# Last down units of the first block by token tile, with the norms and turns of the projections between them, and the low-rank term in padding rows

### What is the reference?

```python
def _L0_ffn_ref(x1, ...):                      # D, H, R = 1024, 2752, 16
    w_up = dequant_nf4(w_up_codes, w_up_absmax, (H, D)).T
    y1 = x1 @ w_up + b_up + x1 @ w_up_lora_a @ w_up_lora_b
    x2 = jax.nn.relu(y1)
    w_down = dequant_nf4(w_down_codes, w_down_absmax, (D, H)).T
    return x2 @ w_down + b_down + x2 @ w_down_lora_a @ w_down_lora_b

x = x + 0.5 * _L0_ffn_ref(_layernorm(x), ...)
x = x + _L0_attn_ref(_layernorm(x), wq, wk, wv, wo)   # rope, top-k of key chunks, softmax
x = x + 0.5 * _L0_ffn_ref(_layernorm(x), ...)
```

### What was edited?

The last three down units of the first block run token tile by token tile. The turns of tiles 0 and 1 stand behind the down products of tiles 1 and 2, that of tile 2 behind tile 3, that of tile 3 behind the first set of projection products. VectorE takes output, moments, inverse root and norm one tile at a time. The low parts of the first four projection weights move from VectorE to GpSimd, the fillers are gone, stores and loads are interleaved on the queue, and buffers are placed so that this is free of overlap. In both blocks the low-rank term lies in the last 32 padding rows of the hidden tile and of the last down unit of each half; its own products are gone.

```diff
@@ TensorE, first block
+            def down_tile(n, t):
+                h, q = split_unit(n)
+                w = [part(n, hl).rearrange("p (j c) -> p j c", j=2) for hl in range(2)]
+                for jj in range(2):
+                    j = 2 * q + jj
+                    for hi, wi in ((0, 0), (0, 1), (1, 0)):
+                        ins = pe.matmul(ps[:, OUT_BANKS[h][t], :], ht[:, hi, j, t * P:(t + 1) * P], w[wi][:, jj, :],
+                                        start=(j == 0 and hi == 0 and wi == 0), stop=(j == HT - 1 and hi == 1))
+                if t == TM - 1:
+                    ins.then_inc(s_use, 1)
+                elif n in LAST:
+                    ins.then_inc(s_out, 1)
...
-                        pe.matmul(out, ha[:, t * P:(t + 1) * P], dnb[:, h * HALF:(h + 1) * HALF], start=False, stop=True).then_inc(s_out, 1)
+                    down_tile(n, t)
+
+            def last_downs(first):
+
+                for t in range(TM):
+                    for n in range(first, UNITS):
+                        if t == 0:
+                            pe.wait_ge(s_lo, n + 1)
+                        down_tile(n, t)
+                    if t == 1:
+                        pe.wait_ge(s_y, TM)
+                        qkv.x_turn(pe, 0)
+                    if t == 2:
+                        qkv.x_turn(pe, 1)
+                pe.wait_ge(s_y, TM + 2)
+                qkv.x_turn(pe, 2)
...
-            for n in range(UP_UNITS + INNER_LAG, UNITS):
+            for n in range(UP_UNITS + INNER_LAG, UNITS - TOGETHER):
                 down(n)
+            last_downs(UNITS - TOGETHER)
@@ TensorE, projection
-        after_low(pe, 1)
-        pe.wait_ge(s_stored, 16 * NT)
-        keep_busy(14)
-        for t in range(2):
-            x_turn(t)
         for i in range(len(ITEMS)):
 
             pe.wait_ge(s_lo, 2 * ITEMS[i][0] + 2)
             products(i)
-            if i + 2 < NT:
-                x_turn(i + 2)
+            if i == 0:
+                x_turn(pe, 3)
             if i:
                 q_turn(pe, i - 1)
@@ VectorE, first block
-            qkv.first_low(dve)
...
-            finish(0)
-            finish(1)
-            qkv.spread(dve, 0, 2)
-            finish(2)
-            qkv.invert(dve, seq, 0, 2)
-            qkv.norm(dve, 0)
-            qkv.norm(dve, 1)
-            finish(3)
-            qkv.spread(dve, 2, 4)
-            qkv.x_lo(dve, 0)
-            qkv.invert(dve, seq, 2, 4)
-            qkv.norm(dve, 2)
-            qkv.x_lo(dve, 1)
-            qkv.norm(dve, 3)
+                qkv.spread(dve, t)
+            for t in range(TM):
+                finish(t)
+                if t:
+                    qkv.x_lo(dve, t - 1)
+                qkv.invert(dve, seq, t)
+                qkv.norm(dve, t)
             qkv.vector(dve)
@@ VectorE, value(n): the low-rank rows go into the last unit of each half
+                if n in LAST:
+
+                    h = LAST.index(n)
+                    dve.wait_ge(s_lora[3], 16)
+                    dve.scalar_tensor_tensor(out=w[:, 0, :], in0=w[:, 0, :], scalar=LEVEL, in1=a[:, 0, :], op0=ALU.add, op1=ALU.mult)
+                    dve.scalar_tensor_tensor(out=w[0:PAD.start, 1, :], in0=w[0:PAD.start, 1, :], scalar=LEVEL, in1=a[0:PAD.start, 1, :],
+                                             op0=ALU.add, op1=ALU.mult)
+                    dve.tensor_copy(w[PAD, 1, :], dnb[:, h * HALF:(h + 1) * HALF]).then_inc(s_value, 1)
@@ ScalarE, projection
-        for c in range(PER):
-            w_hi(c)
-        deviation(0, 2)
+        deviation(0)
+        w_hi(0)
+        w_hi(1)
         x_hi(0)
-        deviation(2, 4)
+        deviation(1)
+        w_hi(2)
+        w_hi(3)
         x_hi(1)
+        deviation(2)
         x_hi(2)
-        v_out(0)
+        deviation(3)
         w_hi(PER)
         x_hi(3)
+        v_out(0)
@@ GpSimd
-            pool.wait_ge(s_out, 2 * TM)
+            qkv.first_low(pool)
+            output_done(pool, 1, TM - 1)
@@ queue of stores and loads
             qkv.load_first(sp)
-            store_y(1)
-            qkv.load_rest(sp)
+            store_y(1, (0, 1))
+            qkv.load_rope(sp)
+            qkv.load_piece(sp, 4)
+            store_y(1, (2,))
+            qkv.load_piece(sp, 5)
+            store_y(1, (3,))
+            qkv.load_rest(sp, 6)
```

More of the change, by code:

```diff
@@ L115 @@
 QkvTiles = namedtuple("QkvTiles", "qa ka va consts wt rope straight crossed qs xt wnat xn")
-Projection = namedtuple("Projection", "load_first load_rest gpsimd scalar moments first_low spread invert norm x_lo vector tensor "
+Projection = namedtuple("Projection", "load_first load_piece load_rope load_rest first_low gpsimd scalar moments spread invert norm x_lo vector x_turn tensor "
                                        "wt1_read xt_read last_low last_turn turns_read first_placed all_placed")
@@ L125, in qkv_tiles @@
     NT = SEQ // P
+    with ExitStack() as under:
+        m = Space(nc, under, "qkv")
+        m.sb("under_x", [P, NT * D])
+        xt_first = m.sb("xt_first", [P, 2, 2, DK, P], F32R)
     with ExitStack() as under:
@@ L137, in qkv_tiles @@
         qs = m.sb("qs", [P, 2, 2, COLS], F32R)
-        m.sb("under_hidden", [P, 312])
-        xt = m.sb("xt", [P, NT, 2, DK, P], F32R)
+        m.sb("under_hidden", [P, 312 + 2 * 2 * D])
+        xt_last = m.sb("xt", [P, 2, 2, DK, P], F32R)
         wt0 = m.sb("wt0", [P, 2, DK, COLS], F32R)
@@ L223, in load_first, with load_rope, load_rest @@
             load_piece(sp, c)
-    def load_rest(sp):
+    def load_rope(sp):
         sp.dma_start(rope[:], d["rope"].rearrange("(t p) r -> p t r", p=P)).then_inc(s_rope, 16)
-        for c in range(PER, PIECES):
+    def load_rest(sp, first):
+        for c in range(first, PIECES):
             load_piece(sp, c)
@@ L358, in moments, with first_low, spread, invert @@
             seq.link(dve.bn_aggr(out=mv[:, t, :], in_=stats[:, t, :, :]))
-    def first_low(dve):
+    def first_low(pool):
         for c in range(PER):
[L362 to L366, removed]
+            pool.wait_ge(s_whi, c + 1)
+            pool.tensor_tensor(weights(c)[1], wnat[:, c % WB, :, :], weights(c)[0].bitcast(F32), ALU.subtract).then_inc(s_wlo_first, 1)
+    def spread(dve, t):
+        if t == 0:
             dve.wait_ge(s_warm, 1)
[L368 to L372, removed]
+        dve.tensor_scalar(var[:, t:t + 1], mv[:, t, 1:2], EPS, None, ALU.add).then_inc(s_var, 1)
+    def invert(dve, seq, t):
+        dve.wait_ge(s_sd, t + 1)
+        inverse_root(dve, seq.link, rstd[:, t:t + 1], var[:, t:t + 1], tmp[:, t:t + 1])
     def norm(dve, t):
@@ L416, in vector @@
         rotate(0)
-        x_lo(dve, 2)
+        x_lo(dve, 3)
         rotate(1)
-        x_lo(dve, 3)
         q_lo(dve, 0)
@@ L437, in last_turn, with x_turn @@
         q_turn(pe, len(ITEMS) - 1)
-    def tensor(pe):
[L440 to L448, removed]
+    def x_turn(pe, t):
+        pe.wait_ge(s_xn, t + 1)
+        for half in range(2):
+            if t == 3:
+                pe.wait_ge(s_lo, 2 * 2 + half + 1)
+            for k in range(4):
+                kk = half * 4 + k
+                ins = pe.transpose(ps[:, PT[t][half], k * P:(k + 1) * P], xn[:, XN[t], kk * P:(kk + 1) * P], ident[:])
+            ins.then_inc(s_pt, 1)
+    def tensor(pe):
         def products(i):
@@ L459, in products @@
                 for j, (xi, wi) in enumerate(((0, 0), (0, 1), (1, 0))):
-                    ins = pe.matmul(ps[:, PQ[i % RING], :], xt[:, t, xi, k, :], wt[turn % 2][:, wi, k, :],
+                    ins = pe.matmul(ps[:, PQ[i % RING], :], xt[t][:, xi, k, :], wt[turn % 2][:, wi, k, :],
                                     start=(k == 0 and j == 0), stop=(k == DK - 1 and j == 2))
             ins.then_inc(s_mm, 1)
-        def keep_busy(times):
-            for _ in range(times):
-                pe.matmul(ps[:, PQ[0], :], wt[0][:, 0, 0, 0:P], wt[0][:, 0, 0, :], start=True, stop=True)
-        after_low(pe, 1)
-        pe.wait_ge(s_stored, 16 * NT)
-        keep_busy(14)
-        for t in range(2):
-            x_turn(t)
         for i in range(len(ITEMS)):
@@ L476, in tensor @@
             products(i)
-            if i + 2 < NT:
-                x_turn(i + 2)
+            if i == 0:
+                x_turn(pe, 3)
             if i:
                 q_turn(pe, i - 1)
-    return Projection(load_first, load_rest, gpsimd, scalar, moments, first_low, spread, invert, norm, x_lo, vector, tensor,
+    return Projection(load_first, load_piece, load_rope, load_rest, first_low, gpsimd, scalar, moments, spread, invert, norm, x_lo, vector, x_turn, tensor,
                       wt1_read, xt_read, last_low, last_turn, turns_read, first_placed, all_placed)
@@ L523, in ffn_first @@
         at = [sum(sizes[:i]) for i in range(len(sizes) + 1)]
-        x, upb_raw, dnb_raw, upa_raw, dna_raw = [early[:, at[i]:at[i + 1]] for i in range(len(sizes))]
+        x, upb_raw, upa_raw, dna_raw = [early[:, at[i]:at[i + 1]] for i in range(len(sizes))]
```

(117 more changed lines are left out.)

51 lines of the change are left out of this document (17 added, 34 removed).

### What did one profiled run look like?

How to read it: one execution, slowest core, us unless ns; L and a number is a source line. 1 busy time by engine, 2 the same in 40 slices (tenths; PEclk the granted TensorE clock), 3 DMA queues, 4 the chain that set the end, 5 groups by cost and what they waited for, 6 DMA issues and landing times.

```text
span 647.9 us, 8580 instructions; the slowest of 8 cores (641.0 to 647.9 us)
## 1 busy us (share of the span) xinstructions
PE 594.1 (92%) x3277; PEld 464.9 (72%) x3277; DVE 496.9 (77%) x837; ACT 422.0 (65%) x437; POOL 97.4 (15%) x101
## 2 busy tenths in 40 slices
PE   0498999999999999999797949999999899999997
PEld 0366778787878888888685835455467899997886
DVE  5989999999996899976745899889657666555442
ACT  6669998998984999972167855666751444444330
POOL 0000000000000000000148744557640000000000
PEclk9788989999999999999898976999999999999999
DMA  8962444444448655445414130112052554445531
GB/s 250 319 237 98 163 166 191 162 167 190 163 165 289 210 195 197 165 175 162 170 42 122 49 129 19 49 34 67 34 166 72 178 180 163 163 164 166 192 130 65
DMA packets 31017, 97.51 MB, mean 150 GB/s; under 512 B 4176, under 2 KB 5328, under 8 KB 30624
## 3 DMA queue, kind: packets, MB, share of 16 engines
q1 hardware_dynamic: 30560, 96.40, 43.3%
q0 software_dynamic: 416, 0.56, 0.3%
HBM read 70.73 MB, written 26.21 MB: 150 GB/s over the span
## 4 chain that ended last, share of the span: by engine, by line
PE 63%; ACT 20%; DVE 11%; DMA 3%; issue 2%; POOL 0%; SPq 0%; DVEq 0%; ACTq 0%
ACT f_wf L702 16%; PE f_ps L982 16%; PE f_ps L1316 10%; PE f_ps L1341 10%; PE f_ps L460 5%; PE at_po L1730 4%; PE at_psc L1744 3%; PE at_pst L1710 3%; PE f_ps L1013 3%; PE at_psc L1687 2%; DVE at_cm L1599 2%; DMA qkv_wnat<-w_qkv 2%; ACT qkv_qa L323 1%; DMA f_wf<-codes 1%; PE f_ps L970 1%
## 5 line engine op out<-in xcount | busy, mean ns | idle before, releaser
L702 ACT ACTIVATE f_wf<-f_wf 128x2048 f32<-128x2048 f32 (+1 forms) x144 | 244.4, 1763 | 16.5 <-DVE f_wf L824 15.5
L982 PE MATMUL f_ps<-f_xt,f_hilo 128*128 128x512 f32 x528 | 132.3, 409 | 3.0 <-DVE f_hilo L847 3.0
L982 PEld LDWEIGHTS f_ps<-f_xt,f_hilo 128*128 128x128 f32 x528 | 105.9, 201 | 28.0 <-DVE f_hilo L847 3.4
L1013 PE MATMUL f_ps<-f_hilo,f_ht 128*128 128x512 f32 x528 | 121.7, 389 | 0.0
L1013 PEld LDWEIGHTS f_ps<-f_hilo,f_ht 128*128 128x128 f32 x528 | 99.2, 188 | 21.3
L1176 DVE TENSOR_TENSOR f_hilo<-f_wf,f_hilo 128x1024 fp32r<-128x1024 f32 x44 | 53.9, 1225 | 41.5 <-ACT f_hilo L1265 41.4
L1265 ACT ACTIVATE f_hilo<-f_wf 128x1024 fp32r<-128x1024 f32 x44 | 46.4, 1055 | 33.7 <-PE f_ps L1341 31.8
L1316 PE MATMUL f_ps<-f_xt,f_hilo 128*128 128x256 f32 x528 | 66.6, 282 | 0.0
L1316 PEld LDWEIGHTS f_ps<-f_xt,f_hilo 128*128 128x128 f32 x528 | 64.7, 188 | 0.2
L1341 PE MATMUL f_ps<-f_hilo,f_ht 128*128 128x512 f32 x264 | 62.4, 395 | 0.0
L1341 PEld LDWEIGHTS f_ps<-f_hilo,f_ht 128*128 128x128 f32 x264 | 49.2, 188 | 11.8
(11 more groups left out here) (174 smaller groups left out, 782.8 us busy)
## 6 DMA issues: line engine op xcount, KB each, us to landing
f_wf<-codes SPq DMA_DIRECT2D x44, 512.0 KB, 4.7
weights<-f_wf SPq DMA_DIRECT2D x44, 512.0 KB, 2.6
f_wf<-weights SPq DMA_DIRECT2D x44, 512.0 KB, 3.4
qkv_wnat<-w_qkv SPq DMA_DIRECT2D x12, 512.0 KB, 5.3
at_wnat<-w_o SPq DMA_DIRECT2D x8, 512.0 KB, 3.4
f_under_h<-x SPq DMA_DIRECT2D x4, 512.0 KB, 8.6
f_under_x<-x SPq DMA_DIRECT2D x1, 2048.0 KB, 12.5
x<-f_under_x SPq DMA_DIRECT2D x8, 256.0 KB, 3.4
```

What stands on the lines that cost most here:

```text
L702: act.activation(chunk(i), chunk(i), ACT.Prelu, scale=scale, bias=bias, alpha=alpha).then_inc(s_chain, 1)
L982: pe.matmul(out, w[wi][:, k, :], xt[:, xi, k, :], start=(k == 0 and wi == 0 and xi == 0), stop=False)
L1013: ins = pe.matmul(out, ht[:, hi, j, t * P:(t + 1) * P], w[wi][:, jj, :], start=(j == 0 and hi == 0 and wi == 0), stop=False)
```

### How long did it take before?

| | |
|---|---|
| median of 3 runs | 645.14 us (644.84 to 645.27) |
| profiled execution | 649.71 us |
| its span, slowest core (core 6) | 647.9 us |
| spans of the 8 cores | 641.0 to 647.9 us |
| PE busy | 594.1 us (92%) |
| DVE busy | 496.9 us (77%) |
| ACT busy | 422.0 us (65%) |
| POOL busy | 97.4 us (15%) |

### Faster or slower?

Run time went down by 1.1%.

The kernel takes 638.42 us (median of 4 runs, 637.68 to 639.45) where the kernel before takes 645.2 us (median of 4, 644.84 to 645.5): ratio 0.9886, with a 95% interval of 0.9856 to 0.9916. The profiled execution took 637.84 us, its slowest core (core 4) spanned 636.1 us, the eight cores 634.4 to 636.1 us. The kernel is 1.1% faster; the difference is small, but no run after is as long as any run before.

What follows compares the result with a forecast made beforehand. TensorE was taken to bound the first block's down product near its end, with a 10.0 us hole behind it from serial VectorE work. Terms 7 + 0.7 + 0.5 less 1 gave about 7 us: 638 us, range 634.5 to 642.

Steps and rivals of the forecast that it cites:

- 7 us earlier projection: Between first block's down product and projection: the 10.0 us hole mostly fills, so the projection starts about 7 us earlier.
- 0.7 us of clock: First set of 24 projection products: without the hole, 0.7 of its 6.42 us at a lowered clock comes back.
- 0.5 us in the second block: Second block: four low-rank products dropped, at most 0.9 us, entered in the sum as 0.5.
- 1 us given back: Later projection stages: they lean on GpSimd and transfers and may return 1 us or so.
- GpSimd's low parts: First projection weights: 2.40 us each, done near 309.5 us before needed, but holding back the fourth weight load and a split.
- about 1.5: Between the down tiles: waits for the norm of tile 0 and for tile 2 add about 1.5 us.
- strongest rival: Down tiles and projection: norm waits, slow GpSimd low parts behind transfers, TensorE stalls, clock falls; 647 us; slower given 0.04.
- four at the end of the first block: End of first block's down product: four low-rank products are gone, 0.9 us.

### Why was the prediction right in its total and wrong in its largest term?

The forecast was 638 us (634.5 to 642) as the sum of 7 us earlier projection, 0.7 us of clock, 0.5 us in the second block, and 1 us given back. The kernel took 638.42 us against 645.2. That the total came out is luck: the largest term came to a third of its size, and others made up for it.

- **What the change won, and by what (the main cause).** About half of the 6.8 us is the low-rank term: with its padding rows alone the kernel took 641.40 us against 644.77 for the kernel before beside it, 3.4 us less. The rest, 3.0 us (641.40 to 638.42), is what the tile order leaves after its costs. With the low parts of the first projection weights on VectorE, the last three units tile by tile instead of unit by unit take the kernel from 644.18 to 635.57 us, 8.6 us. But the unit-by-unit kernel of that pair is a poor one: the norms one by one, the missing fillers and the new order of loads and low parts make it 2.8 us slower than the padding rows alone. Against those (641.40 us) the gain is 5.8 us. The change pays 2.85 us of it back, because it also moved those low parts to GpSimd (638.42 with them there, 635.57 with them on VectorE).

- **The projection begins 7 us earlier: wrong in size.** From the first down product to the first projection product the median core took 133.05 us before and 130.8 after, 2.25 us less. The step that failed was that GpSimd's low parts, 2.40 us each, would be done before they are needed and cost little: a later weight load and a split behind it. They took 2.47 us each, and held VectorE up meanwhile. On the slowest core a norm took 0.81 us alone, and 2.92 and 2.80 us beside them; a step of the inverse root on 128 x 1 numbers 2.12 instead of 0.16. TensorE waited 2.65 and 2.53 us for these norms, and its granted clock fell: 0.76 on average from 304 to 311 us, where 18 down products took 5.68 us. With the low parts on VectorE the same waits were 0.54 and 1.65 us, the clock was 1.00 from 294 to 308 us on the same core, 18 products took 4.36 us, and the distance fell to 128.0 us on the median core, 5.05 us less than before. The remaining 2 us of the 7 are mostly other waits: one of 0.4 us for the last unit's split, and in all 2.86 us for norms where about 1.5 had been put in.

- **This was the strongest rival, in part.** The forecast named slow low parts on GpSimd, stalls between the tiles and a fallen clock as the way to end at 647 us. The stalls came, but by another mechanism than transfers behind GpSimd: VectorE's own instructions waited. The load of the fourth weight piece did come late (ScalarE waited 3.55 us for it on one core), but on all eight cores the split behind it had to wait for TensorE's turn after that, by 1.2 to 5.1 us, so the load was not what stalled it. The Trainium skill, page "SBUF — State Buffer", section "Who interferes with whom", says that VectorE and GpSimd exclude each other on a shared pair of ports when VectorE is in a two-port mode, which a scaling can enter, and the one that came second waits for the whole instruction of the other; and that a VectorE instruction with two SBUF inputs contends with a GpSimd instruction that reads SBUF. The trace agrees for the forms in the stretch: the norm, a scaling with one large SBUF input (2.92 us for 0.81), and the 128 x 1 product of two SBUF operands (2.12 for 0.16) were held, while the 128 x 1 scaling just before it (0.15), the outputs (0.68) and the splits from PSUM (0.69) were not. The norm's recorded start stands 0.02 us before that of the subtraction that held it (291.48 and 291.50 us), so recorded starts this close do not tell which of the two was first.

- **0.7 us of clock in the first projection set: right, and a little short.** It took 6.42 us on the core that the forecast read, 6.49 to 7.04 on the four undisturbed cores of a second profile of the kernel before, and 5.70 to 5.74 on every core after. The whole projection shrank from 55.0 to 53.2 us; the other 0.9 us is no gain but a move: before, the turns of the third and fourth tile stood behind the first and second set, and now that of the third stands ahead of the projection. From the third set on it takes 41.3 us before (core 2) and after (core 4).

- **Low-rank products: right in kind, short in size.** The forecast counted four at the end of the first block (0.9 us, a part of the 7) and 0.5 us in the second. Eight are gone in the first block, and with the padding rows alone its down product was 1.8 us shorter, of which 1.35 us reached the projection. The second block from its first down product to the end took 67.05 us before and 65.7 after, 1.35 us less: four products of 0.23 us, and the output of token tile 0 now runs beside the products of tile 1 (0.69 us each; before, both outputs followed the last product as one stretch of 1.29 us).

- **1 us given back later: wrong.** The later projection stages lean on GpSimd, but no more than before: TensorE waits 3.9 us there for a low part of GpSimd's in both kernels (3.90 and 3.88 us on core 4). From the last projection product to the second block the median is 135.8 us before and after.

- **What the sum left out: the slowest core.** The metric is the slowest of eight. In seven timed runs of the kernel before its slowest core took 642.6 to 644.0 us and its median core 639.7 to 641.3; after the change these were 635.9 to 637.7 and 635.1 to 636.3. The median core gained about 5 us and the slowest about 6.3. Before, every output waited behind the low part of the fourth weight piece, and so for its load: where that ended 2.76 us later on one core than on another, the first projection product was 2.76 us later too. The new order takes the outputs out from behind it. With the padding rows alone, which leave them there, the cores still end 633.2 to 639.7 us; after the change they end 634.4 to 636.1.

### What carries over to other kernels?

Work taken off a busy VectorE for an idle GpSimd is free only if VectorE has nothing to do meanwhile that GpSimd can hold up. Ask which of its instructions will run beside it, in which form (here scalings of 128 x 1,024 numbers and small products of two SBUF operands were held), and whether they stand on the path: here 9.8 us of "hidden" work on GpSimd cost 2.85 us that 4.9 us on VectorE did not. Interleaving consumer and producer tile by tile pays when the chain between them is serial (5.8 us here over the best kernel measured without it), but each tile's chain must then fit beside one tile's products (4.36 us for 18 of them), so a hold-up of 2 us in it is a wait, twice. A change of several parts can hold one that costs time without the others, so measure against the best kernel without the main part as well. When a total comes out right, check it by stages on cores that are undisturbed in both profiles: the first profile of the kernel before had 2.5 us in the attention and 2.1 us in the first up product, on the median core, that the undisturbed cores of its second profile do not show.

### What did the runs show of the hardware?

- A GpSimd subtraction of 128 x 1,024 numbers held even a VectorE instruction on one number a partition for 2.12 us (0.16 alone), when that had two SBUF operands. In the kernel with the last units unit by unit one norm met two GpSimd instructions in a row, a subtraction (2.4 us) and then a memset stretch of 1.85 us: it took 4.72 us.
- The hold works the other way as well: on core 2 after the change a GpSimd subtraction that met the norm of 0.81 us took 2.83 us, where the one before it took 2.42.
- With no wait before or in it, the same 96 products of the output projection took 24.09 us in one execution of the kernel before and 22.10 in another, at a granted clock of 0.91 and 1.00 from 470 to 490 us. What decides this was not found.
- On four cores of one execution the granted clock was 0.81 from 400 to 500 us, where two others had 1.00; their attention took 150.5 us for 135.8.
